# Sturm passes of an eigensolver: the shifted diagonal of two of sixteen segments is made by GpSimd in one operation instead of by ScalarE in 28

**Profiler page.** The page is one execution under the profiler, slowest core; times in us unless marked ns, Lnnn a source line. Parts: engine busy times, 40 slices in busy tenths (PEclk is TensorE's granted clock), DMA queues, the critical chain, the costliest instruction groups (busy, mean ns, idle before and its releaser), DMA issues. The chain is left out here.

```text
span 4316.2 us, 76873 instructions
## 1 busy us (share of the span) xinstructions
PE 3274.1 (76%) x22412; PEld 2424.0 (56%) x22412; DVE 3344.9 (77%) x21713; ACT 1761.6 (41%) x6955; POOL 99.7 (2%) x185
## 2 busy tenths in 40 slices
PE   5787887777777777766666778778768418999997
PEld 5776776676676666666655445444434404555554
DVE  8898988888898888977777888898889983333332
ACT  2333343333333333333333546555547302444443
POOL 0000000000000000000000000000000000100010
PEclk5555555555555555555555889889879759999999
DMA  3000000000000000000000000000000000000000
GB/s 102 2 2 2 2 2 2 2 2 2 2 2 1 1 1 1 1 1 1 1 1 1 1 1 1 1 1 1 1 1 1 1 20 1 5 5 10 5 5 10
DMA packets 15166, 22.12 MB, mean 5 GB/s; under 512 B 621, under 2 KB 10394, under 8 KB 14234
## 3 DMA queue, kind: packets, MB, share of 16 engines
q1 hardware_dynamic: 14746, 17.20, 1.3%
HBM read 10.90 MB, written 6.29 MB: 4 GB/s over the span
## 5 line engine op out<-in xcount | busy, mean ns | idle before, releaser
L1262 PE MATMUL hh_redc<-hh_rc,g_ones 128*128 128x1 f32 x1020 | 299.0, 362 | 374.8 <-DVE hh_rc L885 374.8
L1231 PEld LDWEIGHTS hh_yps<-hh_XR,g_ag 128*128 128x128 bf16 x11469 | 509.6, 116 | 60.2 <-issue 58.2
L1180 ACT ACTIVATE hh_ry<-hh_z,g_ident 128x1 f32<-128x1 f32 x510 | 150.2, 294 | 871.4 <-DVE hh_z L876 844.5
L1262 PEld LDWEIGHTS hh_redc<-hh_rc,g_ones 128*128 128x128 f32 x1020 | 255.4, 311 | 442.9 <-DVE hh_rc L885 442.9
L1231 PE MATMUL hh_yps<-hh_XR,g_ag 128*128 128x3 bf16 x11469 | 417.8, 167 | 45.9 <-issue 44.0
L1265 PE MATMUL hh_upd<-hh_ry,g_ones 128*128 128x2 f32 x1020 | 284.3, 348 | 99.2 <-DVE hh_ry L897 80.5
L616 PE MATMUL p_gate<-p_hs,g_wihT 128*128 128x256 f32 (+2 forms) x624 | 319.7, 620 | 16.2 <-DVE p_hh L473 9.1
L1265 PEld LDWEIGHTS hh_upd<-hh_ry,g_ones 128*128 128x128 f32 x1020 | 255.4, 311 | 127.5 <-issue 127.0
L532 ACT ACTIVATE p_ga<-p_gate,g_bl 128x256 f32<-128x256 f32 (+2 forms) x312 | 175.5, 564 | 333.0 <-PE p_gate L618 226.4
L1690 DVE TENSOR_TENSOR g_YT<-ew_C,ew_PR 128x56 f32<-128x56 f32 x1280 | 277.0, 216 | 41.7
L1227 PE MATMUL hh_redb<-hh_red,g_ones 128*128 128x2 f32 x1022 | 285.2, 349 | 31.5 <-ACT hh_sqa L1162 7.1
(11 more groups left out here) (478 smaller groups left out, 7789.9 us busy)
## 6 DMA issues: line engine op xcount, KB each, us to landing
out_dram<-p_ob SPq DMA_DIRECT2D x16, 256.0 KB, 2.4
g_V<-in_adj_dram SPq DMA_DIRECT2D x1, 1024.0 KB, 5.7
lstm_weights<-g_wihT SPq DMA_DIRECT2D x1, 1024.0 KB, 4.0
lstm_weights<-g_whhT SPq DMA_DIRECT2D x1, 1024.0 KB, 6.0
g_wihT<-lstm_weights SPq DMA_DIRECT2D x1, 1024.0 KB, 4.7
g_whhT<-lstm_weights SPq DMA_DIRECT2D x1, 1024.0 KB, 6.8
g_w<-in_L_gnn_W_dram SPq DMA_DIRECT2D x1, 512.0 KB
su_w<-in_L_gnn_W_dram SPq DMA_DIRECT2D x2, 128.0 KB
```

The costliest lines, as they stand in the source:

```text
L1231: mm = t.matmul(yps[:, 3*mb:3*mb+3], Ab[:, k, nb, mb*P:(mb+1)*P], XH[:, nb, 1::2], start=(nb==kb and k==0), stop=(nb==3 and k==2))
L1262: t.matmul(redc[:, j:j+1], ones[:], rc[:], start=True, stop=True).then_inc(S['redc'], 1)
```

**Starting point.**

| What | Value |
|---|---|
| time, median of 3 (lowest, highest) | 4314.94 us (4314.36, 4319.4) |
| time of the profiled execution, its span | 4317.93 us, 4316.2 us |
| the five Sturm passes lie at | 2380 to 3206 us of the span |
| VectorE busy from 2565 to 2725 us, inside pass two | 140.71 of 160 us |
| TensorE busy, ScalarE busy in the same stretch | 120.10 us, 90.47 us |
| GpSimd busy in the same stretch | 2.27 us |
| a step's multiply and add on VectorE (128 x 56) | 0.21 us each, overlapping, a step every 0.5 us |
| a two-input operation of GpSimd on 1 or 2 elements | 0.19 to 0.24 us |
| a two-input operation of VectorE on 8 elements, in the stage after the passes | 0.15 to 0.17 us |
| idle time of ScalarE before the signs of the first segment, pass one | 3.73 us |
| the longest wait of the recurrence for `C`, at segment five of pass one | 9.01 us |

**Reference program.**

```python
h = jnp.maximum(_layernorm(x, axis=-1), 0.0)
x = x + _L0_gnn_ref(h, adj, adj, ...)            # runs on TensorE and ScalarE beside the Sturm passes
...
def _L2_gnn_ref(features, A, W1, b1, W2, b2):
    deg = jnp.sum(A, axis=0) + jnp.sum(A, axis=1) - jnp.diagonal(A)
    d_inv_sqrt = jnp.where(deg > 0, jax.lax.rsqrt(deg), 0.0)
    L_norm = d_inv_sqrt[:, None] * (jnp.diag(deg) - A) * d_inv_sqrt[None, :]
    _, U = jnp.linalg.eigh(L_norm)
    agg = jnp.einsum('mn,bnd->bmd', U.T, features)
    ...
```

**Modification.**

`C` of segments three and four is made by GpSimd in one operation (128 partitions x 1792 elements) that reads the diagonal and the shifts `SG` with broadcasts, as VectorE's operation for segments one and two does. It starts on the semaphore `sg`, which VectorE raises as the shifts are ready, just before its own operation. ScalarE's four groups of seven activations for these segments are gone, and the left-over network units that stood between them follow one another. The recurrence waits for the new semaphore `second` at segment three, and the counts of `cgen` are lowered to fit.

```diff
@@ semaphores @@
-        S = {n:PS('ew_'+n) for n in 'ch term minor scale sg first cgen dp ...
+        S = {n:PS('ew_'+n) for n in 'ch term minor scale sg first second cgen dp ...
@@ gpsimd @@
                 for it in range(NPASS):
+                    g.wait_ge(S['sg'], it+1)
+                    g.tensor_tensor(C[:, 2*SEG:4*SEG, :].rearrange("p j (c l) -> p (j c) l", c=2),
+                            flat(DP[:, 2*SEG:4*SEG, :]).unsqueeze(2).broadcast_to([P, 4*SEG, LANES]),
+                            SG[:].unsqueeze(1).broadcast_to([P, 4*SEG, LANES]), ALU.subtract).then_inc(S['second'], 1)
                     if done[it]:
@@ scalar @@
                     a.wait_ge(S['sg'], it+1)
-                    for q in range(4):
-                        shifted(2, 4, range(7*q, 7*q+7))
-                        take(late[:1])
-                        late = late[1:]
+                    take(late)
+                    late = []
@@ vector @@
                                 elif k==2:
-                                    v.wait_ge(S['cgen'], 16*it+4)
+                                    v.wait_ge(S['second'], it+1)
                                 elif k%4==0:
-                                    v.wait_ge(S['cgen'], 16*it+4*(k//4)+4)
+                                    v.wait_ge(S['cgen'], 12*it+4*(k//4))
```

More of the change, by code:

```diff
@@ L1415, in eigvals @@
         mps = negs[:, 480:484]
-        S = {n:PS('ew_'+n) for n in 'ch term minor scale sg first cgen dp seg sgn pair same cntd cnt H m mread half lnvar lnrs ln0 hn unit taken st mv var rs ln1'.split()}
+        S = {n:PS('ew_'+n) for n in 'ch term minor scale sg first second cgen dp seg sgn pair same cntd cnt H m mread half lnvar lnrs ln0 hn unit taken st mv var rs ln1'.split()}
         HALF = SEG*BOTH//2
```

**Effect.** Run time stayed within half a per cent, up by 0.23%.

| | median | runs (lowest to highest) |
|---|---|---|
| before | 4315.81 us | 11 (4314.02 to 4319.4) |
| changed | 4326.32 us | 11 (4324.84 to 4327.72) |

The changed kernel is slower: ratio 1.0023, 95% interval 1.0014 to 1.0032, about 10 us. Three experiments ran later on one chip, with the kernel before (4316.65 us) and the changed kernel (4324.38 us) beside them: there the difference is 7.7 us, ratio 1.0020 (1.0010 to 1.0029).

What follows compares the result with a forecast made beforehand. VectorE's serial chain of small two-input operations was taken as the bound in the Sturm passes. 4314.9 us plus 19 of held multiplies less 3 of shorter waits gave 4331 us, 8 times in 10 between 4317 and 4343.

Steps and rivals of the forecast that it cites:

- held VectorE: The first multiply of VectorE's chain waits about 3.8 us for GpSimd in each of five passes: 19 us on the path.
- shorter waits: In the Sturm passes, the chain's waits for ScalarE's later segments, 37.2 us in ten, shrink; 3 us credited.
- The main cause: At each pass start, GpSimd's two-input operation cannot run beside VectorE's two-input operations and delays the chain's first multiply, about 3.8 us.
- the length of GpSimd's operation: GpSimd's 1792-element operation in each pass: 4.1 us, from about 2.2 ns an element and a fixed part of about 0.2 us.
- ScalarE's relief: 6.85 us taken off ScalarE per pass lie off the path and can only shorten the chain's later waits; 3 us credited.
- its way to no loss at all: Inside each pass, later waits shrink by the late start and freed ScalarE lets TensorE run earlier: 4311 us; no separate chance.
- this longest wait: First pass, 9.01 us: ScalarE has caught up before it, so most is behind TensorE's network units and stays.
- the argument about ScalarE: ScalarE's 28 activations for segments three and four, 6.85 us per pass, end long before VectorE's chain reads them: off the path.

**Why the forecast of a slower kernel held, and where its sum was off.**

The forecast was 4331 us (4317 to 4343), 16 us slower; measured were 10.5 us, and 7.7 us beside the experiments. Its sum was 19 us of held VectorE less 3 us of shorter waits; the traces have 13.4 us less 5 to 6. Both errors push the forecast up. It gave 0.78 to slower by over 0.2%. The slowdown is clear, but its ratios, 1.0023 and 1.0020, lie at that bound, so which side of it the kernel fell on was partly luck.

**The main cause, right.** GpSimd's one operation per pass, which reads two SBUF inputs, holds back the first multiply of VectorE's serial recurrence. That multiply takes 2.90 us instead of 0.22, 13.4 us in five passes, and this is the cause of the slowdown. Three runs show it. With GpSimd's operation alone added to the kernel before, and ScalarE's work untouched, the kernel took 4326.1 us, as slow as with the change (4324.4 and 4326.3). With GpSimd writing the same memory without reading any, the multiply took 0.22 us and the kernel 4311.2 us, 13.2 below the changed one. With GpSimd started only after VectorE's own large operation, its operation ended 0.2 us later against the start of the pass, and the multiply took 3.12 us. Whether a GpSimd operation with one input would hold it as well was not tested. The evidence in the trace of before was enough for this: a GpSimd group drawn out by one VectorE operation, and an 8-element VectorE operation drawn out by a GpSimd one.

The Trainium skill, page "SBUF — State Buffer", section "Who interferes with whom", says that a VectorE instruction with two SBUF inputs contends with a GpSimd instruction that reads SBUF and not with one that only writes it. The section "SBUF: two separate sides" of that page adds that the one that starts first keeps the other out for the whole instruction. These runs agree: the multiply took 2.90 us beside a subtraction, and VectorE's large operation an undisturbed 2.02 us beside a memset.

**The step that was mis-sized: the length of GpSimd's operation.** It was worked out as 4.1 us, and the hold as 3.8 us a pass, from a 128-element operation of 0.48 us with 0.2 us taken off as fixed: 2.2 ns an element, carried over a factor of 14 in size. By itself the operation takes 3.21 us, less than 1.8 ns an element, and the hold is 2.68 us. In five passes that is 5.6 us too much in the forecast. A short operation was a poor ruler for a long one: a tenth of a microsecond of misjudged fixed cost becomes 1.4 us.

The Trainium skill, page "GPSIMD Engine Reference", section "3.1 Elementwise — side-by-side cycle accounting", gives 4497 ns for a two-input addition of 2048 fp32 elements; scaled to 1792 that is an estimate of 3.9 us, also above the 3.21 us measured here, where both inputs are broadcasts.

**The step that was wrong in kind: what shortens the waits.** The forecast credited 3 us to ScalarE's relief, and named as its way to no loss at all that the waits would shrink by as much as the chain starts late while ScalarE's relief lets TensorE's units run earlier. The waits shrank from 37.2 to 31.1 us (32.3 in a second profile), and on top of the late chain ScalarE's relief adds nothing to that: with all 28 activations put back and only the hold left, the waits were 32.7 us and passes two to five were equal to the changed kernel's within 0.04 us. Two things move the waits, and the traces tell them apart.

The first is plain catching up. Where TensorE is busy with left-over network units from the pass before, these run at its own pace from the start of a pass, whether or not the recurrence is late, and the late recurrence finds its data ready. Pass five, segment five, shows it. The kernel before (the shifts are ready where their negation starts, 3044.89; timeline rows of ScalarE, then of the waiting multiply):

```profile
3082.72 0.60 ACT L1466 ACTIVATE g_U<-ew_ring 128x512 f32<-128x512 f32 x1 [1.26 <-PE ew_ring L1548]
3083.22 2.27 ACT L1439 ACTIVATE ew_C<-g_YT,ew_NSG 128x128 f32<-128x128 f32 x7
...
3085.52 0.22 DVE L1676 TENSOR_TENSOR g_YT<-ew_PR,g_YT 128x56 f32<-128x56 f32 x1 [2.84 <-ACT ew_C L1439]
```

The changed kernel (shifts ready at 3052.02):

```profile
3088.81 0.60 ACT L1470 ACTIVATE g_U<-ew_ring 128x512 f32<-128x512 f32 x1 [1.63 <-PE ew_ring L1550]
3089.30 2.28 ACT L1443 ACTIVATE ew_C<-g_YT,ew_NSG 128x128 f32<-128x128 f32 x7
```

With GpSimd's operation added and ScalarE's work kept (shifts ready at 3053.23):

```profile
3090.27 0.60 ACT L1470 ACTIVATE g_U<-ew_ring 128x512 f32<-128x512 f32 x1 [1.26 <-PE ew_ring L1553]
3090.77 2.28 ACT L1443 ACTIVATE ew_C<-g_YT,ew_NSG 128x128 f32<-128x128 f32 x7
```

Counted from there, TensorE's unit is taken off by ScalarE at 37.8, 36.8 and 37.0 us, so it did not move back with the chain; TensorE is busy for 36.5 of the first 40.6 us in the first and the third. The recurrence wanted its data at 37.8 us before and 2.7 us later with the hold. The last activations end at 40.6, 39.6 and 39.8 us, ahead of that, and a wait of 2.84 us is gone. With the memset in GpSimd's place, so with ScalarE relieved and the chain on time, they end at 36.9 us and the same wait is gone too. There TensorE had its high clock for all of that stretch as well (granted 1.00, against 0.95 before), so how much of it ScalarE's relief gave is not separated. In pass three TensorE had to wait for signs just before the units ahead of the last activations (2.22 us before, 3.63 us changed), so these units moved back with the chain, and the wait at segment five stayed (2.13 and 2.07 us).

The second is TensorE's clock, and it is behind most of the rest. Pass four, the unit ahead of segment thirteen, then the waiting multiply of the recurrence, in the kernel before:

```profile
2985.04 5.40 PE L1578 MATMUL ew_ring<-g_AHT,g_V 128*128 128x512 f32 x8 [2.26 <-ACT g_V L1457]
...
3001.32 0.22 DVE L1676 TENSOR_TENSOR g_YT<-ew_PR,g_YT 128x56 f32<-128x56 f32 x1 [5.11 <-ACT ew_C L1439]
```

The changed kernel:

```profile
2993.92 3.70 PE L1580 MATMUL ew_ring<-g_AHT,g_V 128*128 128x512 f32 x8 [2.26 <-ACT g_V L1461]
...
3008.50 0.22 DVE L1678 TENSOR_TENSOR g_YT<-ew_PR,g_YT 128x56 f32<-128x56 f32 x1 [3.42 <-ACT ew_C L1443]
```

The same eight matmuls take 1.70 us less, and the wait is 1.69 us shorter. The granted clock over them was 0.68 before (3.4 us of it at 1.2 GHz, the rest at 2.4) and 1.00 after. With GpSimd's operation started later they took 5.40 us again, at 0.68, and the wait was 5.13 us. In all three TensorE had waited the same 2.26 us just before, so what made the clock fall in two of them is not shown. Three other waits go the same way, each with one of TensorE's units ahead of it (us):

| pass, segment | TensorE's unit, before and changed | granted clock over it | wait, before and changed |
|---|---|---|---|
| 2, nine | 6.61, 5.41 | 0.55, 0.68 | 4.18, 2.97 |
| 3, nine | 5.18, 6.67 | 0.71, 0.55 | 1.92, 3.44 |
| 4, nine | 8.73, 7.03 | 0.80, 1.00 | 5.62, 3.94 |
| 4, thirteen | 5.40, 3.70 | 0.68, 1.00 | 5.11, 3.42 |

So of the 6.1 us, 2.8 are the late chain catching up, and about 3.1 (1.2 - 1.5 + 1.7 + 1.7) lie where TensorE's clock was high in one kernel and low in the other. The order of the work alone does not give that part. It does go with the delay: it came out the same in all three profiles with a multiply of 2.90 us.

In pass one nothing is left over from an earlier pass. TensorE and ScalarE start on the signs of the first segment, which come 2.7 us later like everything else, and the wait of 9.01 us stays (9.38 us). The forecast read this one rightly. What varies from profile to profile in pass one is again the clock: it stood at 1.2 GHz until 18.6 us after the shifts were ready in the kernel before, and until 22.0 and 23.1 us in two profiles of the changed kernel. A unit of eight matmuls that runs then took 5.22, 5.50 and 6.05 us, and the wait was 9.01, 9.38 and 9.93 us. The forecast's mistake was to take this longest wait for the typical one.

**What held of the argument about ScalarE.** The work taken off ScalarE, 31.4 us of busy time in all, was off the path, as forecast: in the kernel before, the activations ended 13 us before they were read in passes one and two, and 5 to 6 us before in passes three to five, where network units stood between them. On top of a late chain its removal gave nothing; with the chain on time (the memset run) the passes were 2.8 us shorter than before. That is near the 3 us credited, but 1.7 us of it is the wait at segment thirteen of pass four, where the eight matmuls took 3.70 us instead of 5.40, and in pass two another unit took 5.23 us instead of 6.61, so the agreement is luck.

**What to carry to other kernels.**

Moving element-wise work from ScalarE to GpSimd is not free for VectorE, even when nobody waits for the result: here a GpSimd operation that reads SBUF, beside a serial chain of small two-input VectorE operations, cost the chain 2.7 to 2.9 us of the 3.2 us it takes, and the profile books it as busy time of one tiny operation. Look at the maximum duration of a group, not at its mean or its waits. To see whether relieving an engine or the added delay moves the later waits, run the delay alone and leave the relief out. And before a wait behind TensorE is put down to the order of the work, compare the duration and granted clock of the matmuls ahead of it in both profiles.

**What the runs showed of the hardware that was not expected.**

A two-input GpSimd operation does not always hold VectorE for its whole length. In the changed kernel's timeline, ahead of the passes, GpSimd raises 64 elements to a power in 10.69 us:

```profile
2366.61 0.69 DVE L1137 TENSOR_TENSOR g_D<-g_D,hh_SIG 128x510 f32<-128x510 f32 x1
...
2368.49 10.69 POOL L1427 TENSOR_TENSOR g_lnr<-g_lnr,g_YT 128x64 f32<-128x64 f32 x1 [0.24 <-DVE g_lnr L1625]
2368.65 0.81 DVE L1628 TENSOR_TENSOR g_ME<-g_E 128x512 f32<-128x512 f32 x1
...
2370.82 0.69 DVE L1635 TENSOR_TENSOR ew_C<-ew_C,g_E 128x512 f32<-128x512 f32 x1
```

A two-input VectorE operation of 512 elements takes 0.69 us in the middle of it, as long as one of 510 elements ahead of it; only the one that starts 0.16 us after GpSimd is longer, by 0.12 us. The Trainium skill, page "SBUF — State Buffer", section "SBUF: two separate sides", says that whichever starts first has the shared ports "for the whole instruction". For this operation that is too strict, and the measurement decides. One reading is that the hold lasts while GpSimd reads and not while it computes: 64 elements are read soon, 1792 take all of the operation. No run here varied that, so it is not shown.

The other surprise is the size of the one-sided loss. VectorE makes 1792 elements of `C` in 2.02 us. The same number given to GpSimd cost 2.68 us of VectorE's time all the same.
